# Sums of the third part added up in the PSUM banks, and a last node tile of 64 rows

**Profiler page.** One profiled execution on the slowest core, in us unless ns is written; L12 is line 12 of the kernel. 1 busy time (PEld: TensorE's weight loads), 2 busy tenths in 40 slices (PEclk: granted clock), 3 DMA queues, 4 the chain that ended last, 5 costly groups with the idle time before them and its releaser, 6 DMA issues.

```text
span 1063.0 us, 19960 instructions
## 1 busy us (share of the span) xinstructions
PE 768.9 (72%) x6902; PEld 633.0 (60%) x6903; DVE 719.8 (68%) x1857; ACT 332.2 (31%) x772; POOL 494.6 (47%) x542
## 2 busy tenths in 40 slices
PE   3565673333577777676766379999999997399995
PEld 2453542222465666565545247888888886388884
DVE  5879759857688888888887577777877753422221
ACT  2123232122223322222210024555555545022221
POOL 0377677777777777767777101010101010144442
PEclk9995566555667666756565589999999999599998
DMA  8689367556644544443432311232322293345552
GB/s 262 185 204 258 104 156 202 156 146 178 170 118 108 139 131 119 130 117 103 133 91 76 106 38 58 73 110 73 96 87 95 74 359 152 100 149 174 172 175 70
DMA packets 113240, 144.74 MB, mean 136 GB/s; under 512 B 48383, under 2 KB 82613, under 8 KB 113015
## 3 DMA queue, kind: packets, MB, share of 16 engines
q1 hardware_dynamic: 72839, 80.92, 29.0%
q0 software_dynamic: 18880, 38.01, 11.5%
q10 hardware_dynamic: 21424, 24.56, 7.0%
HBM read 79.51 MB, written 64.53 MB: 136 GB/s over the span
## 4 chain that ended last, share of the span: by engine, by line
PE 58%; DVE 19%; issue 9%; POOL 8%; DMA 3%; ACT 2%; ACTq 0%; DVEq 0%; POOLq 0%; SPq 0%
PE bank L901 12%; PE bank L1138 10%; PE bank L1020 9%; POOL sorted_edges L516 7%; DVE arena L1310 4%; PE bank L984 3%; PE bank L993 3%; PE bank L962 3%; DVE work L1321 3%; PE bank L881 3%; PE bank L858 2%; PE bank L1128 2%; PE bank L1013 2%; PE bank L1044 2%; DVE work L1326 2%
## 5 line engine op out<-in xcount | busy, mean ns | idle before, releaser
L516 POOL DMA_INDIRECT sorted_edges<-work x416 | 405.2, 974 | 182.0 <-issue 126.9
L901 PE MATMUL bank<-recs,w_sb 80*64 80x144 f32 (+2 forms) x912 | 108.4, 413 | 62.6 <-DVE arena L1380 27.2
L901 PEld LDWEIGHTS bank<-recs,w_sb 80*64 80x64 f32 (+2 forms) x912 | 90.8, 203 | 77.4 <-issue 77.4
L528 POOL TENSOR_SCALAR v<-mv 128x2 f32<-128x2 f32 x27 | 10.5, 388 | 261.1 <-DVE mv L1580 223.6
L1138 PE MATMUL bank<-arena 128*128 x464 | 106.6, 384 | 0.0
L612 ACT ACTIVATE arena<-bank,from_p 128x1024 bf16<-128x1024 f32 x52 | 57.7, 1110 | 139.2 <-PE bank L831 122.4
L1020 PE MATMUL bank<-work,w_sb 128*128 128x128 f32 x800 | 99.3, 277 | 0.0
L1310 DVE TENSOR_SCALAR arena<-keys,arena 128x101 bf16<-128x101 bf16 x416 | 99.1, 330 | 0.1
L1020 PEld LDWEIGHTS bank<-work,w_sb 128*128 128x128 f32 x800 | 95.1, 192 | 1.2
L1138 PEld LDWEIGHTS bank<-arena 128*128 128x128 f32 x464 | 87.0, 192 | 11.6 <-issue 0.5
L858 PE MATMUL bank<-arena,uppb 128*128 128x101 bf16 x416 | 40.5, 265 | 72.7 <-DVE work L1321 72.7
(11 more groups left out here) (222 smaller groups left out, 1406.6 us busy)
## 6 DMA issues: line engine op xcount, KB each, us to landing
arena<-in_edge_rows SPq DMA_DIRECT2D x26, 584.0 KB, 4.6
sorted_edges<-work SPq DMA_DIRECT2D x8, 1850.0 KB
node_rows<-arena ACTq DMA_DIRECT2D x25, 512.0 KB, 4.7
arena<-in_L_ffn_Wd SPq DMA_DIRECT2D x8, 1024.0 KB, 14.4
arena<-sorted_edges SPq DMA_DIRECT2D x25, 296.0 KB, 4.2
sorted_edges<-work POOLq DMA_INDIRECT x416
w_sb<-sorted_edges SPq DMA_DIRECT2D x19, 296.0 KB
sorted_edges<-work SPq DMA_DIRECT2D x3, 1665.0 KB
```

What stands on the lines that cost most here:

```text
L516: gp.indirect_dma_start(out=srt[:, :], out_offset=bass.IndirectOffsetOnAxis(ap=posi[:, c * CHUNK + t:c * CHUNK + t + 1], axis=0), in_=rec[ ...
L901: done = nc.tensor.matmul(ps[3 + q // 2][h * P:(h + 1) * P, q % 2 * BW:(q % 2 + 1) * BW], sl_ring[n % SL_RING][0:CAPS[part], b, 0:P], sl_o ...
```

**Starting point.**

| what | value |
|---|---|
| time, median of 3 (lowest, highest) | 1067.23 us (1065.8, 1070.33) |
| profiled execution: time, span | 1064.7 us, 1063.0 us |
| PE busy | 768.9 us (72%) |
| DVE busy | 719.8 us (68%) |
| POOL busy | 494.6 us (47%) |
| ACT busy | 332.2 us (31%) |
| mean granted TensorE clock | 0.787 of full speed |

**Computes.**

```
x      (3125, 256) nodes; src, dst (53125) edges sorted by dst; edge_attr (53125, 64), weight, 3 + 5 factors
layer 1:  xn = layernorm(x);  p = xn @ W_down + b_down                    (64 wide)
          pair = p[dst] * edge_attr_64 * edge_weight
          agg0, agg1 (5 planes), aggh (3 planes) = segment_sum(pair * {1, factors}, src)
          node = [ (p*agg0) @ W_up0 + b, sum((p*agg1) @ W_up1)^2, sum((p*aggh) @ W_uph)^2 ]
          x = x + silu(layernorm(node @ W_n1 + b)) @ W_n2 + b + xn
layer 2:  H = gelu(layernorm(x) @ W1 + b1)                                (1024 wide)
          probs = softmax(H @ Wg + bg);  e = argmax(probs)
          x = x + probs[e] * (H @ Wd[e] + bd[e])                          (8 experts)
```

**Modification.** In part 2, PE first puts the tile's sums of `agg` into the two banks with two matmuls by the identity (128 x 128, 288 columns each, f32), the eight matmuls of the piece add to them there, and ACT copies the banks back to `agg`; DVE's additions go. PE's next piece waits for that copy. DVE waits for the last copy before it sets the branch. The pieces are spread anew: 5 or 6 after every chunk, where there were 6 or 7 up to chunk 19 and 4 or 5 from chunk 20 on. The last node tile is computed with 64 rows (it has 53 nodes) in lift, gelu, turn_back, hidden rows, gate and logits.

```diff
-DUE_AT = ... (0, 6, 12, 18, 24, 30, 36, 43, 50, 54, 58, 62, 66, 70, 75)
+DUE_AT = ... (0, 5, 11, 16, 22, 27, 33, 38, 44, 49, 55, 60, 65, 70, 75)
+LAST = L // 2
...
+        def held(t):
+            return LAST if isinstance(t, int) and t == NT - 1 else L
...
             def copy_sums(n):
                 part, t = SUMS[n]
-                if part == 1:
+                if part:
                     act.wait_ge(s["sl_ps"], n + 1)
...
                 if part == 2:
-                    if t:
-                        pe.wait_ge(s["sl_add"], 2 * t)
-                    else:
-                        pe.wait_ge(s["sl_cp"], NT)
+                    pe.wait_ge(s["sl_cp"], NT + t)
+                    for k in range(2):
+                        nc.tensor.matmul(ps[3 + k][:, 0:2 * BW], ident[:, :],
+                                         agg[:, 4 * t + 2 * k:4 * t + 2 * k + 2, :, :].rearrange("p q s w -> p (q s w)"),
+                                         start=True, stop=False, skip_group_check=True)
                 for q in range(4):
...
-                                                start=(part == 2 or part == 0 and q % 2 == 0), stop=True, skip_group_check=True)
+                                                start=(part == 0 and q % 2 == 0), stop=True, skip_group_check=True)
...
-            def slot_add(n):
-                part, t = SUMS[n]
-                if part == 2:
-                    dve.wait_ge(s["sl_ps"], n + 1)
-                    dve.wait_ge(s["sl_cp"], t + 1)
-                    for k in range(2):
-                        row = agg[:, 4 * t + 2 * k:4 * t + 2 * k + 2, :, :].rearrange("p q s w -> p (q s w)")
-                        dve.tensor_tensor(row, row, ps[3 + k][:, 0:2 * BW], ALU.add).then_inc(s["sl_add"], 1)
...
                 for n in due(c):
                     slot_hot(n)
-                    if n:
-                        slot_add(n - 1)
-            slot_add(len(SUMS) - 1)
...
+            dve.wait_ge(s["sl_cp"], 2 * NT)
             dve.wait_ge(s["sum_ps"], 1)
...
-            def hidden(out_, a, lo):
+            def hidden(out_, a, lo, n_):
                 for m in range(HALF):
                     for k in range(2):
-                        done = nc.tensor.matmul(out_[:, m * L:(m + 1) * L], w1_sb[:, k, (lo + m) * L:(lo + m + 1) * L],
-                                                a[:, k, :], start=(k == 0), stop=(k == 1))
+                        done = nc.tensor.matmul(out_[:, m * L:m * L + n_], w1_sb[:, k, (lo + m) * L:(lo + m + 1) * L],
+                                                a[:, k, 0:n_], start=(k == 0), stop=(k == 1))
...
```

More of the change, by code:

```diff
@@ L50 @@
 SUMS = [(p, t) for t in range(NT) for p in (0, 1)] + [(2, t) for t in range(NT)]
-DUE_AT = dict(zip(range(LATE, CHUNKS + 1), (0, 6, 12, 18, 24, 30, 36, 43, 50, 54, 58, 62, 66, 70, 75)))
+DUE_AT = dict(zip(range(LATE, CHUNKS + 1), (0, 5, 11, 16, 22, 27, 33, 38, 44, 49, 55, 60, 65, 70, 75)))
 SL_RING = 4
@@ L287, in gnn_moe @@
             oh_ready rank_done rank_read base_ready base_set rel_v rel_ready near_ps abs_v pick_v gx_ps gx_read flds_v flds_a place_v rank_v pos_ready sum_in sum_ps spill_set
-            sl_oh sl_ohs sl_ps sl_cp sl_add x_b oh_w ohs_ready agg_ps agg_sb
+            sl_oh sl_ohs sl_ps sl_cp x_b oh_w ohs_ready agg_ps agg_sb
             nx_ready up_ps left_sb up_sb red_sb n1_ps n1_read ln_m ln_e ln_r ln_v sil_in tanh_out sil_out th_ps th_sb y_ps y_read
@@ L723, in gathered @@
                 act.wait_ge(s["g4_ps"], t + 1 + 1)
[L724 to L729, removed]
+                act.activation(g4[:, 0:held(t)], ps[5][:, D:D + held(t)], ACT.Copy).then_inc(s["g4_sb"], 1)
             def gelu(h):
@@ L735, in run @@
                     act.wait_ge(s["g4_ps"], t + 1)
-                    gelus(6 + h, hh, h * HALF).then_inc(s["h_sb"], 1)
+                    for m in range(HALF):
+                        lo = h * HALF + m
+                        done = act.activation(hh[:, lo, 0:held(t)], ps[6 + h][:, m * L:m * L + held(t)], ACT.Gelu, bias=b1c[:, lo:lo + 1])
+                    done.then_inc(s["h_sb"], 1)
                 return run
@@ L744, in run @@
                         act.wait_ge(st_h[par], 16 * (t // 2))
-                    act.activation(hr[par][:, h * HALF * L:(h + 1) * HALF * L], ps[6 + h][:, :], ACT.Copy).then_inc(s["hr_sb"], 1)
+                    act.activation(hr[par][0:held(t), h * HALF * L:(h + 1) * HALF * L], ps[6 + h][0:held(t), :], ACT.Copy).then_inc(s["hr_sb"], 1)
                 return run
@@ L1036, in run @@
                         pe.wait_ge(s["ld_w1"], 16)
-                    hidden(ps[6 + h], hx[par], h * HALF).then_inc(s["h_ps"], 1)
+                    hidden(ps[6 + h], hx[par], h * HALF, held(t)).then_inc(s["h_ps"], 1)
                 return run
@@ L1043, in run @@
                     for m in range(HALF):
-                        done = nc.tensor.transpose(ps[6 + h][:, m * L:(m + 1) * L], hh[:, h * HALF + m, :], ident[:, :])
+                        done = nc.tensor.transpose(ps[6 + h][0:held(t), m * L:(m + 1) * L], hh[:, h * HALF + m, 0:held(t)], ident[:, :])
                     done.then_inc(s["hr_ps"], 1)
@@ L1054, in gate @@
                     g = m % 4 * (L // 4)
-                    done = nc.tensor.matmul(ps[5][g:g + L // 4, D:D + L], wgs[:, m, :], hh[:, m, :], start=(m < 4), stop=(m >= 4))
+                    done = nc.tensor.matmul(ps[5][g:g + L // 4, D:D + held(t)], wgs[:, m, :], hh[:, m, 0:held(t)], start=(m < 4), stop=(m >= 4))
                 done.then_inc(s["g4_ps"], 1)
@@ L1061, in logits @@
                 pe.wait_ge(s["g_read"], t + 3)
-                nc.tensor.matmul(ps[4][:, D:D + NE], g4[:, :], fours[:, :], start=True, stop=True).then_inc(s["g_ps"], 1)
+                nc.tensor.matmul(ps[4][0:held(t), D:D + NE], g4[:, 0:held(t)], fours[:, :], start=True, stop=True).then_inc(s["g_ps"], 1)
             def fused():
@@ L1491, in _ @@
             dve.memset(front[:, :, 0], 0.0)
+            dve.memset(lg[:, NT - 1, :], 0.0)
             def route(g):
@@ L1621, in take_g @@
                 dve.wait_ge(s["g_ps"], t + 1)
-                dve.tensor_tensor(lg[:, bass.ds(t, 1), :], ps[4][:, D:D + NE].unsqueeze(1), bgr[:, :].unsqueeze(1), ALU.add).then_inc(s["g_read"], 1)
+                dve.tensor_tensor(lg[0:held(t), bass.ds(t, 1), :], ps[4][0:held(t), D:D + NE].unsqueeze(1), bgr[0:held(t), :].unsqueeze(1), ALU.add).then_inc(s["g_read"], 1)
             def routed(t, par):
@@ L1763, in _ @@
             dve.wait_ge(v, own())
-            dve.tensor_scalar(row_of[:, :], row_of[:, :], float(NT * L - 1), None, ALU.min).then_inc(s["ids_rdy"], 1)
+            dve.tensor_scalar(row_of[:, :], row_of[:, :], float(N - 1), None, ALU.min).then_inc(s["ids_rdy"], 1)
             def finish(i, j, first=False):
```

**Estimate beforehand.** PE's pieces were to bound the late chunks, about 31 us each, above POOL's 20.4 us. Their end 38 us later, less about 5 us for the check, 1 us for the tile and some lead, gave 1094 us, 27 us more; range 1068 to 1115 us.

**Effect.** Change in run time: +0.99%.

| | before | after |
|---|---|---|
| time, median (lowest, highest), 4 runs each | 1066.51 us (1064.7, 1070.33) | 1079.29 us (1073.07, 1083.74) |
| profiled execution: time, span | 1064.7 us, 1063.0 us | 1073.07 us, 1071.3 us |
| DVE busy | 719.8 us | 700.2 us |
| PE busy | 768.9 us | 776.1 us |
| ACT busy | 332.2 us | 349.2 us |

The change makes the kernel slower by 1%: ratio 1.0099, 95% interval 1.0055 to 1.0143. Measured again beside its variants it gave 1077.31 us against 1068.55 us, ratio 1.0082 (1.0061 to 1.0102). I had forecast 1094 us, 27 us or 2.5% slower, with a range from 1068 us. The direction is right, the size more than twice too large.

What follows compares the result with a forecast made beforehand.

Steps and rivals of the forecast that it cites:

- Where the kernel is bound: Late chunks: PE and DVE take turns, 21.2 us per chunk; POOL's sixteen indirect DMAs, 20.4 us, almost as tight.
- the short tile: Last node tile cut to 64 rows: 1 us set against the forecast loss.
- A piece as a pair: A part 2 piece becomes like a pair of parts 0 and 1: 5.0 us at low clock, 3.3 us at full.
- The clock: Late chunks: mean TensorE clock 0.67, as in the stretch of paired pieces, a third of the time at full.
- my own mix: Five-piece chunk: 34.5 us at low clock, 26 us at full; at mean clock 0.67 about 31 us.
- The rest of a chunk: Late chunk outside its pieces: 9.5 us, much of it paced by DVE, kept at either clock.
- The end of the chunks: Chunks 21 to 25 start about 472 us, take 155 us, end near 625 us instead of 587 us: 38 us more.
- The check that would hide: DVE's check of the layout now hides behind PE: about 5 us gained.
- The way to the other side: TensorE holds full clock, last chunks fall to POOL's 20.4 us, check hidden: 1057 us; faster by over 0.5%, chance 0.11.
- the lead: Chunks up to 20 may gain some microseconds of lead, set against the forecast loss.

**Why the direction of the prediction was right and its size wrong.**

**Where the kernel is bound.** I had read the late chunks as PE and DVE taking turns with POOL, at 20.4 us per chunk, nearly as tight. That holds: from chunk 15 up to chunk 20 the changed kernel moves at POOL's 20.4 us, and from chunk 22 on POOL waits 1.9 to 4.8 us before each chunk for records that stand behind PE's pieces.

**The main cause.** The larger part of the loss comes from the new spread of the pieces, which moved work into the late chunks, where PE's time per chunk then lies above POOL's 20.4 us. Chunk 21 got two pieces more than before (six for four) and chunks 22 to 24 one more each (five for four). Five pieces of 3.24 us and 7.9 us for the rest of the chunk, counted from the end of the last copy, make 24.1 us. POOL took 98.65 us from chunk 21 to chunk 25 where it had taken 86.14 us, 12.5 us more; the lighter chunks before had given a lead of 6.5 us. With one piece left out of each of chunks 21 to 24, and all else as in the change, the kernel took 1061.73 us instead of 1077.31 us, and POOL 84.25 us instead of 99.2 us for these chunks. That the pieces there set the pace is shown by this; what the spread by itself is worth is shown by two pairs of runs. The change with the pieces due as before had a ratio of 1.0026 against 1.0082 for the full change, 0.56% less. And DVE's additions on the new spread with the short tile had 1.0041 (1.001 to 1.0071), against 0.9984 for the short tile alone, 0.57% more. Each of these two has an interval of about 0.37% to either side.

**A piece as a pair.** I had priced a piece with identity matmuls as twice the PE work of eight matmuls, 5.0 us at the low clock and 3.3 us at the full one. This was right: the traces show 3.24 us at the full clock, and 5.28 us at the low one (two matmuls by the identity 2.26 us, eight matmuls 2.14 us, the copy and hand-over the rest).

**The clock, the step that failed.** I had carried over a mean clock of 0.67 from the stretch where pieces come in pairs, and so took a third of the time at full. The late chunks ran at 0.91 and 0.90. With the identity matmuls taken out of the changed kernel it was 0.60, and with DVE adding 0.57. So the added matmuls themselves brought the full clock, and in the late chunks they paid for most of their own time: without them these chunks took 96.2 us instead of 98.65 us. The Trainium skill, TensorE: Matmul & The Clock Gate, "Part 1: The HAM clock gate", says that "the default state is throttled, and activity releases the throttle"; by that rule more matmuls can cost less than their time at the low clock, and the trace agrees (0.91 with them, 0.60 without). They were not free: without them the whole kernel's ratio was 0.9989 instead of 1.0082. For a chunk I had forecast 34.5 us at the low clock, 26 us at the full one and 31 us in the mix; at nearly the full clock it was 23.8 to 24.9 us from chunk 22 on. Put into my own mix, a clock of 0.91 gives 34.5 - 0.82 x 8.5 = 27.5 us, so the clock accounts for about 3.5 us of the 31 us; the next paragraph has the rest.

**The rest of a chunk.** I had kept 9.5 us at either clock. At the full clock PE needs 8.8 us from the end of one chunk's last piece to the next chunk's first, since its ranks and gather shrink; without the identity matmuls, at the low clock, it is still 9.5 us. I had also counted a copy by ACT behind the fifth piece, 0.85 us, for which the ranks don't wait. Together this was 1.6 us per chunk too large.

**The end of the chunks.** I had PE begin chunk 21 at 472 us and need 31 us for each of five chunks, to the end near 625 us. It began at 463.4 us, with more of a lead than I had allowed, and needed 131.5 us, 26.3 us each, to the last copy's end at 594.9 us. The price of a chunk was (31 - 26.3) x 5 = 24 us too high and the start 8.6 us too late, and I had rounded 627 us down to 625 us: 30 us in all. The 26.3 us are a mean over chunk 21, which has six pieces, and four chunks of five.

**The check that would hide, a second miss.** I had counted 5 us gained because DVE's check of the layout would no longer follow the last addition. It did run earlier, but the last indirect DMA and its landing set the same end: the first one-hot of the node tiles came 9.0 us after that DMA began before the change, and 9.6 us after it with the change. Nothing was gained. That is read from two single executions; no run isolated it. The chains show it. The end of the chunks in the kernel before:

```profile
590.84 0.60 DVE flaw L1477
...
593.49 4.22 DMA arena<-sorted_edges
...
598.19 1.36 DVE arena L1525
```

And the same place with the change, where the scatter's landing takes the check's place:

```profile
594.16 0.72 ACT arena L646 x2
...
595.43 4.28 DMA sorted_edges<-work
...
600.55 2.88 DMA arena<-sorted_edges
...
605.06 1.36 DVE arena L1518
```

**The way to the other side.** I had named 1057 us for the case that the full clock holds and the chunks fall to POOL's pace. The clock did hold, and the chunks still did not fall to 20.4 us, because five pieces are too many even so. Only with a piece less per chunk did they, to 20.4 us in chunks 22 and 23.

**Luck in the direction.** Two of my errors ran against each other. The chunks ended 7.9 us later than before (594.9 for 587 us), not 38 us. Of these 38 us I had then taken off 11 us for the check, the short tile and the lead, of which nothing came on top: the lead is already in the start at 463.4 us, and the check and the tile gained nothing that can be seen. With the measured end of the chunks my sum would have given 7.9 - 11 = -3 us, a slightly faster kernel. So the direction came out right because the price of the late chunks was too high.

**The sum.** The measured difference is 12.8 us in the first comparison and 8.8 us in the second. Of the 8.3 us between the two profiled executions 6.1 us had arisen when the last chunk began, and 2.1 us lie behind the last indirect DMA. The parts measured by themselves come to 0.41% (spread and tile), 0.26% (sums and tile) and -0.16% (tile), which add up to 0.41 + 0.26 + 0.16 = 0.83% for the whole, where 0.82% was measured. So the spread's share is about 0.57%, and that of the new sums 0.42%, some 4.5 us (0.26 + 0.16, and 0.82 - 0.41 = 0.41 from the other pair), again with about 0.37% to either side of each. The sums are thus the second cause, smaller or of like size. The traces put 2 us of it in the late chunks (98.65 against 96.5 us with DVE adding) and perhaps 3 us behind the chunks, which the last section tells of. Why the sums lost anything there stays open.

**What to carry to other kernels.**

Before adding work to one engine per step of a pipeline that another engine paces, compare its time per step with the pacing engine's. Here one more piece of 3.24 us per chunk, two in one of them, turned 21.5 us per chunk, close to POOL's 20.4 us, into 24.7 us and a starved POOL. Price added matmuls at both clocks, and ask whether they themselves raise it: the clock of a neighbouring stretch is a poor guide. Work taken off an engine is worth only the waits that it ends last; 20 us of DVE time went here for nothing.

**What was unexpected of the hardware.**

More matmul work took less PE time: over 140 us the changed kernel had PE busy for 93.00 us with the identity matmuls, at clock 0.91, and for 95.26 us without them, at 0.60. That is PE's busy time and not the kernel's, which was 0.9% shorter without them. The full clock stayed with PE idle for a large part of the time: in the stretch from 500 to 510 us PE was busy for 6.00 of 10 us at clock 1.00, while in the kernel before the clock was at 0.50 with PE busy for 4.11 of 5 us (445 to 450 us).

There is a sign of a later cost. After the chunks PE waits for the scatter. With the identity matmuls the clock falls to 0.50 in that wait; without them it is at 0.50 already. In the four profiles with identity matmuls it came back 30 to 35 us after the last indirect DMA had begun, in the four without them 20 to 30 us after. From that DMA to the rank matmuls behind the node tiles it took 314.2 to 316.6 us with them and 311.1 to 313.5 us without, some 2.7 us more on average. From that DMA to the end of the kernel it took 474.9 to 477.3 us with them and 471.6 to 473.8 us without. These are single executions, and no run isolated it.
